# Cross-attention over 16 sequences: a step's weighted values in one block, a new order of units, and two norm chains up front

**Profile.** One profiled execution on the slowest core, in us unless ns is written; L12 is line 12 of the kernel. 1 busy time (PEld: TensorE's weight loads), 2 busy tenths in 40 slices (PEclk: granted clock), 3 DMA queues, 4 the chain that ended last, 5 costly groups with the idle time before them and its releaser, 6 DMA issues.

```text
span 524.5 us, 14758 instructions
## 1 busy us (share of the span) xinstructions
PE 493.9 (94%) x6461; PEld 428.3 (82%) x6461; DVE 353.2 (67%) x627; ACT 289.5 (55%) x453; POOL 95.8 (18%) x71
## 2 busy tenths in 40 slices
PE   8985999989999998899989998999999989998978
PEld 7965988878887887788878887888888878896768
DVE  5468327977798777596948486777575675755563
ACT  4506357464847474646546484748383846546630
POOL 0000003121313131222213120313131222212310
PEclk9996999999999999999999999999999999998989
DMA  8990210333242404225140503021212142010012
GB/s 264 326 315 7 87 58 1 117 91 120 62 134 74 134 19 126 55 67 172 58 122 7 163 18 109 17 90 37 88 38 88 38 135 67 2 54 1 3 53 64
DMA packets 32505, 45.67 MB, mean 87 GB/s; under 512 B 6264, under 2 KB 24616, under 8 KB 32440
## 3 DMA queue, kind: packets, MB, share of 16 engines
q1 hardware_dynamic: 32440, 44.72, 28.2%
HBM read 40.63 MB, written 4.07 MB: 85 GB/s over the span
## 4 chain that ended last, share of the span: by engine, by line
PE 56%; DVE 19%; DMA 12%; issue 4%; POOL 4%; SPq 3%; ACT 2%; POOLq 0%; DVEq 0%
PE ps_w L347 13%; PE ps_w L348 11%; PE ps_w L349 11%; PE ps_s L483 6%; DVE probs L1031 5%; PE ps_av L503 4%; DMA ctx_sb<-in_ctx 4%; PE ps_av L514 4%; POOL maxima L863 4%; DVE stats L874 3%; DMA std_bc<-std_scratch 3%; DVE maxima L1026 2%; DVE maxima L1022 2%; DMA out_columns_dram<-x_all 2%; DVE kT L1016 2%
## 5 line engine op out<-in xcount | busy, mean ns | idle before, releaser
L863 POOL PARTITION_ALL_REDUCE maxima<-maxima x64 | 94.8, 1481 | 387.3 <-DVE maxima L1026 387.3
L723 ACT ACTIVATE probs<-ps_s,key_all 128x400 f32<-128x400 f32 x180 | 110.1, 681 | 32.8 <-PE ps_s L483 31.1
L730 ACT ACTIVATE probs<-probs 128x1200 f32<-128x1200 f32 x60 | 72.4, 1207 | 62.3 <-DVE probs L1031 62.3
L1031 DVE TENSOR_TENSOR probs<-probs,maxima 128x1200 f32<-128x1200 f32 x60 | 84.2, 1403 | 21.4 <-POOL maxima L863 21.4
L483 PEld LDWEIGHTS ps_s<-q_sb,kT 32*128 32x128 f32 x1536 | 49.2, 185 | 17.9 <-issue 11.8
L483 PE MATMUL ps_s<-q_sb,kT 32*128 32x100 f32 x1536 | 59.9, 283 | 2.0 <-ACT probs L723 1.5
L1016 DVE SCALAR_TENSOR_TENSOR kT<-std_bc,kv_bias,ps_w 128x361 f32<-128x361 f32 x60 | 35.0, 588 | 20.2 <-PE ps_w L349 15.6
L1022 DVE TENSOR_TENSOR maxima<-probs 128x400 f32<-128x400 f32 x60 | 34.0, 567 | 21.1 <-ACT probs L723 21.1
L347 PE MATMUL ps_w<-wqh,wkh 128*128 128x362 f32 x128 | 43.5, 340 | 1.0 <-issue 1.0
L739 ACT COPY attn_all<-ps_av 128x500 f32<-128x500 f32 x15 | 8.6, 576 | 61.4 <-PE ps_av L514 61.4
L349 PE MATMUL ps_w<-wqh,wkl 128*128 128x362 f32 x128 | 42.0, 328 | 0.3 <-issue 0.3
(11 more groups left out here) (166 smaller groups left out, 958.8 us busy)
## 6 DMA issues: line engine op xcount, KB each, us to landing
cT<-in_ctxT SPq DMA_DIRECT2D x16, 722.0 KB, 4.4
ctx_sb<-in_ctx SPq DMA_DIRECT2D x16, 512.0 KB, 4.1
ctx_sb<-in_ctx SPq DMA_DIRECT2D x16, 210.0 KB, 4.9
std_bc<-std_scratch SPq DMA_DIRECT2D x16, 192.0 KB, 4.7
recip_bc<-recip_scratch SPq DMA_DIRECT2D x60, 50.0 KB, 2.0
v_all<-in_xT SPq DMA_DIRECT2D x3, 800.0 KB, 11.4
x_all<-in_xT SPq DMA_DIRECT2D x12, 200.0 KB, 3.9
out_columns_dram<-x_all SPq DMA_DIRECT2D x12, 200.0 KB, 3.0
```

The lines of the kernel that those rows point to most:

```text
L723: nc.scalar.activation(probs_of(b)[:, g, c].rearrange("p (j t) -> p j t", j=HG), ps_s[:, :, c * T:(c + 1) * T], ACT.Identity, bias=key_all ...
L730: nc.scalar.activation(probs_of(b)[:, g], probs_of(b)[:, g], ACT.Exp, scale=scale).then_inc(probs_ready, 1)
L863: nc.gpsimd.partition_all_reduce(rowmax[:, g % 2], colmax[:, g % 2], P, bass.bass_isa.ReduceOp.max).then_inc(rowmax_ready, 1)
L1031: nc.vector.tensor_tensor(probs_of(b)[:, g], probs_of(b)[:, g], rowmax[:, g % 2:g % 2 + 1].to_broadcast([P, SC, GT]), ALU.subtract).then_i ...
```

**Old kernel.**

| | before |
|---|---|
| median of 3 runs | 526.51 us (525.08 to 530.67) |
| profiled execution, its own time | 526.22 us |
| its span | 524.5 us |
| TensorE busy | 493.9 us (94%) |
| VectorE busy | 353.2 us (67%) |
| ScalarE busy | 289.5 us (55%) |
| GpSimd busy | 95.8 us (18%) |
| mean granted TensorE clock | 0.983 |

**Reference program.**

```python
# x (16, 100, 512); ctx_2048 (16, 361, 512); 16 heads of 32; the mask is all true
a = layer_norm(audio_kv) * gamma + beta
Q = heads(hidden_states @ Wq.T); K = heads(a @ Wk.T); V = heads(a @ Wv.T)
scores = where(mask, Q @ K.T * scale, -inf)
out = softmax(scores) @ V
return hidden_states + tanh(gate) * (merge_heads(out) @ Wo.T)
```

**Change tried.** The order of TensorE's units in a step changes, all weighted values and the probability sums stand in one block at its end, the PSUM banks of K, V and the output pieces are dealt out anew, the context for the projections is loaded in halves, statistics of sequences 3 and 4 and their norm chain move into the prologue, and the orders of VectorE, ScalarE and SyncE follow.

```diff
-NORM_GROUPS = [(0, 3, -1), (3, 2, 0), (5, 3, 2), (8, 4, 5), (12, 4, 9)]
-STATS_STEP = [-1, -1, -1, 0, 0, 1, 2, 2, 3, 4, 5, 5, 6, 7, 8, 9]
+NORM_GROUPS = [(0, 3, -1), (3, 2, -1), (5, 3, 2), (8, 3, 5), (11, 3, 8), (14, 2, 10)]
+STATS_STEP = [-1, -1, -1, -1, -1, 0, 1, 2, 3, 4, 5, 6, 7, 8, 9, 10]
...
-        out_bank = ps_w[:, 1]
+        out_bank = ps_w[:, 0]
...
-            return ps_s[:, g] if b == 0 else ps_w[:, (0, 1, 0, 2)[g]]
+            return ps_s[:, g] if b == 0 else ps_w[:, g % 2]
...
-            return ps_w[:, c] if b == 0 else ps_w[:, 2 - c]
+            if b == 0:
+                return ps_w[:, c]
+            return ps_w[:, 1 if b == LAST and c == 1 else 2]
...
 # TensorE, prologue
                     elif i == 2 and k == 1:
                         weight_sums(1)
-                    elif i == 2 and k == 3:
+                    elif i == QN - 1 and k == 1:
                         weight_mean(1)
-                    elif i == QN - 1 and k == 0:
-                        pe.wait_ge(ident_ready, 2)
-                        std_transpose(0, ps_s[:, 0])
...
             for g in range(G):
                 k_projection(0, g)
+                if g == 1:
+                    pe.wait_ge(ident_ready, 2)
+                    pe.wait_ge(q_kept, G * QN)
+                    std_transpose(0, ps_av)
...
 # TensorE, a step
                 scores(b, 0)
+                v_projection(n, 0)
+                scores(b, 1)
                 k_projection(n, 0)
                 k_projection(n, 1)
...
-                scores(b, 1)
-                v_projection(n, 0)
                 scores(b, 2)
+                v_projection(n, 1)
+                scores(b, 3)
                 k_projection(n, 2)
-                scores(b, 3)
-                values(b, 0)
-                values(b, 1)
-                v_projection(n, 1)
                 k_projection(n, 3)
+                v_projection(n, 2)
...
-                v_projection(n, 2)
...
                     out_projection(b - QB)
-                values(b, 2)
-                values(b, 3)
+                for g in range(G):
+                    values(b, g)
                 probability_sums(b)
...
 # VectorE, prologue
-            layer_norm_stats(0)
             split_xT_lo(2, 0)
             split_xT_lo(2, 1)
-            layer_norm_stats(1)
+            layer_norm_stats(0)
             split_xT_lo(2, 2)
             split_xT_lo(2, 3)
+            centre(0, 0)
+            centre(0, 1)
+            split_centred_lo(0, 0)
...
+            layer_norm_stats(1)
+            split_xT_lo(3, 2)
+            split_xT_lo(3, 3)
             layer_norm_stats(2)
             norm_factors(0)
...
             for g in range(G):
                 keep_k(0, g)
+            layer_norm_stats(3)
+            layer_norm_stats(4)
+            norm_factors(1)
+            dve.wait_ge(gate_ready, 1)
             for k in range(DC):
-                keep_nT_lo(1, k)
-            dve.wait_ge(gate_ready, 1)
+                dve.wait_ge(wo_hi, k + 1)
+                nc.vector.scalar_tensor_tensor(wol[:, k], wo_raw[:, k], gate_sb[:, 1:2], woh[:, k],
+                                               ALU.mult, ALU.subtract).then_inc(wo_lo, 1)
...
 # VectorE, a step
                 column_maximum(b, 0)
-                keep_k(n, 0)
-                keep_k(n, 1)
+                keep_nT_lo(b + 2, 0)
+                keep_nT_lo(b + 2, 1)
                 shift(b, 0)
                 column_maximum(b, 1)
                 if b >= 1:
                     scale_attn(b - 1)
+                keep_k(n, 0)
                 shift(b, 1)
+                keep_k(n, 1)
                 column_maximum(b, 2)
-                keep_k(n, 2)
...
+                keep_k(n, 2)
+                keep_k(n, 3)
+                shift(b, 3)
...
 # VectorE, tail
             column_maximum(LAST, 1)
+            invert_sums(b)
             shift(LAST, 1)
             column_maximum(LAST, 2)
-            invert_sums(b)
...
+            scale_attn(b)
             finish_out(PIECES - 1)
-            scale_attn(b)
```

More of the change, by code:

```diff
@@ L146, in xattn_program, with piece_bank @@
         bias_bank = ps_s[:, 0]
-        out_bank = ps_w[:, 1]
+        out_bank = ps_w[:, 0]
+        def piece_bank(u):
+            return ps_w[:, 1] if u == PIECES - 1 else out_bank
         last_probs = q_sb[:, :, 0:SC * GT].rearrange("p g (c n) -> p g c n", c=SC)
@@ L170, in xattn_program @@
         xT_in = [sem("xT_in0"), sem("xT_in1")]
-        ctx_in, cT_in = [sem("ctx_in0"), sem("ctx_in1")], sem("cT_in")
+        ctx_in, cT_in = [sem("ctx_in0"), sem("ctx_in1")], [sem("cT_in0"), sem("cT_in1")]
         x_in, x_last_in = [sem("x_in0"), sem("x_in1")], sem("x_last_in")
@@ L219, in load_ctx, with load_cT @@
                 sp.dma_start(ctx_sb[0:S_LAST, b % 2, SC - 1], ctx[b, (SC - 1) * P:S]).then_inc(ctx_in[b % 2], 16)
-            def load_cT(b):
+            def load_cT(b, half):
+                k0 = half * DC // 2
                 if b >= 1:
-                    sp.wait_ge(nT_lo, DC * b)
-                sp.dma_start(cT[:], ctxT[b].rearrange("(k p) s -> p k s", p=P)).then_inc(cT_in, 16)
+                    sp.wait_ge(nT_lo, DC * (b - 1) + k0 + DC // 2)
+                sp.dma_start(cT[:, k0:k0 + DC // 2], ctxT[b, k0 * P:(k0 + DC // 2) * P].rearrange("(k p) s -> p k s", p=P)
+                             ).then_inc(cT_in[half], 16)
             def load_xT(i):
@@ L291, in _ @@
             sp.dma_start(wv_raw, weights(wvT)).then_inc(wv_in, 16)
-            load_cT(0)
+            load_cT(0, 0)
+            load_cT(0, 1)
+            load_xT(3)
             load_ctx(2)
-            load_xT(3)
             sp.dma_start(wo_raw, weights(woT)).then_inc(wo_in, 16)
@@ L297, in _ @@
             load_ctx(4)
+            load_cT(1, 0)
+            load_cT(1, 1)
             write_std(0)
@@ L300, in _ @@
             spread_std(1)
-            load_cT(1)
-            load_cT(2)
-            next_ctx = 5
+            load_cT(2, 0)
+            load_cT(2, 1)
+            load_ctx(5)
+            load_ctx(6)
+            next_ctx = 7
             for b in range(B):
@@ L308, in _ @@
                     spread_recips(b - 1)
+                if b + 3 < B:
+                    load_cT(b + 3, 0)
+                if b == QB - 1:
+                    sp.wait_ge(ob_ready, 1)
+                if b >= QB - 1 and b - QB + 1 < PIECES:
+                    load_x(b - QB + 1)
                 for i, (_, _, at) in enumerate(NORM_GROUPS):
@@ L312, in _ @@
                 if b + 3 < B:
-                    load_cT(b + 3)
+                    load_cT(b + 3, 1)
+                if b + 2 < B:
+                    spread_std(b + 2)
                 while next_ctx < B and STATS_STEP[next_ctx - 2] <= b:
@@ L317, in _ @@
                     next_ctx += 1
[L318 to L323, removed]
                 if b == B - 4:
@@ L328, in _ @@
                                  ).then_inc(x_last_in, 16)
-                if b >= QB:
+                if QB <= b < LAST - 1:
                     store(b - QB)
-                    if b - QB + 2 < PIECES:
-                        load_x(b - QB + 2)
+            store(PIECES - 2)
+            store(PIECES - 1)
             for m in range(DC):
@@ L433, in k_projection @@
                         pe.wait_ge(bias_ready, 1)
-                    elif g == 2:
+                    elif g == G - 1:
                         pe.wait_ge(centred, 2 * DC)
                 elif g == 0:
-                    pe.wait_ge(v_kept, SC * b)
-                elif g == 1:
+                    pe.wait_ge(k_kept, G * b - 1)
                     if b == 2:
@@ L443, in k_projection @@
                         pe.wait_ge(out_ready, b - QB - 1)
[L444 to L447, removed]
+                elif g == 1:
+                    pe.wait_ge(k_kept, G * b)
+                else:
+                    pe.wait_ge(k_kept, G * b + g - 1)
                 for k in range(DC):
@@ L461, in v_projection @@
                 elif c == 0:
-                    pe.wait_ge(k_kept, G * b if b < LAST else G * B)
+                    pe.wait_ge(nT_lo, DC * (b + 1))
+                    pe.wait_ge(v_kept, SC * b)
+                elif b == LAST and c == 1:
+                    pe.wait_ge(k_kept, G * B)
+                elif b == LAST:
+                    pe.wait_ge(v_kept, SC * b + 1)
                 else:
-                    pe.wait_ge(k_kept, G * b + c + 1)
+                    pe.wait_ge(v_kept, SC * b + c)
                 for k in range(DC):
@@ L492, in values @@
                     if b == 0:
-                        pe.wait_ge(q_kept, G * QN)
+                        pe.wait_ge(std_kept, 1)
                     else:
@@ L523, in last_values @@
                     pe.wait_ge(attn_kept, LAST)
-                elif g == G - 1:
-                    pe.wait_ge(out_ready, PIECES)
+                elif g >= 2:
+                    pe.wait_ge(out_ready, PIECES - 4 + g)
                 for c in range(SC):
```

(158 more changed lines are left out.)

1 line of the change is left out of this document (removed).

**After the run.** Change in run time: -4.3%.

The changed kernel takes 505.8 us (median of 4 runs, 504.74 to 507.1) where the kernel before took 528.59 us beside it (525.08 to 531.99): a ratio of 0.957, with a 95% interval of 0.9493 to 0.9648. The forecast was 515 us with a range from 507 to 523; the kernel is faster than that range.

What follows compares the result with a forecast made beforehand. The prediction took TensorE, busy 94% of the span, to bound the kernel, with only its waits to win. Prologue 6 to 7 us, steps 0 to 13 net 3 to 4 and tail 2 made about 12 us: 515 us, range 507 to 523.

Steps and rivals of the forecast that it cites:

- The prologue's mechanism: Prologue: centring the weights ahead of the statistics and asking for the value weights' mean later gives 6 to 7 us back.
- the price of VectorE's extra work in step 0: Step 0: about 10 us more VectorE work ahead of the first column maximum, about 4 us of it expected to show.
- The later request for the mean: Prologue: asking later for the value weights' mean, which waited 7.7 us, as part of the 6 to 7 us gain.
- 379 us for fourteen steps without waits: Steps 0 to 13: about 379 us without waits in place of 386.9, so some 8 us are waiting.
- the forecast's reason: Steps 0 to 13: part of some 8 us waiting is early standard deviations, spread only after a context load awaiting statistics.
- The single block of weighted values: Steps 0 to 13: single blocks switch TensorE's tile shape no less often than before; no gain was counted for them.
- the forecast's 2 us: Tail, 62.6 us before: inverting the sums one group earlier should give 2 us.
- The way to a slower kernel: VectorE's 10 us show fully in step 0, every step waits half a microsecond or more: about 531 us; slower chance 0.09.

**Why the kernel got faster by more than was forecast.**

The forecast added 6 to 7 us in the prologue, 3 to 4 in steps 0 to 13 and 2 in the tail. The profile gave 9.3, 5.7 and 4.9. The prologue's mechanism was right, and the steps' as far as the traces show; what failed are three terms of the sum: the low clock behind the prologue's wait was left out (2.4 us), the price of VectorE's extra work in step 0 was put at 4 us and was 0.8, and in the tail the forecast looked at VectorE, while ScalarE's order, worth 3.7 us, was not in the sum.

**The main cause**, with 9.3 of the 19.9 us by which the profiled span is shorter, is that TensorE no longer waits in the prologue for VectorE. Before, VectorE took the statistics of three sequences and a norm chain before it centred the key weights, and the third of these statistics waited for a context load until 33.45 us. Behind the centring stood the split of the last block of x, so TensorE stood still for 7.7 us. With only the statistics of sequences 1 and 2 and the chain put back ahead of the centring, the changed kernel took 515.5 us in place of 505.8, and TensorE waited 8.1 us in the prologue in place of 1.2.

**The prologue: mechanism right, size wrong.** 6 to 7 us were expected from a wait of 7.7 us; it gave 9.3 us. The wait itself shrank by 6.5 us, from 7.7 to 1.2. Nearly all the rest is the clock: the kernel before ran slowly behind the wait. Its timeline around the wait:

```profile
36.32 0.34 PE L347 MATMUL ps_av<-nTh,wqh 128*128 128x400 f32 x1
36.50 0.34 PE L348 MATMUL ps_av<-nTl,wqh 128*128 128x400 f32 x1
...
44.71 2.08 PE L374 MATMUL ps_s<-x_all,maxima 128*128 128x512 f32 x2 [7.68 <-ACT x_all L686]
...
47.25 0.54 PE L349 MATMUL ps_w<-nTh,wql 128*128 128x400 f32 x1
47.58 0.54 PE L347 MATMUL ps_w<-nTh,wqh 128*128 128x400 f32 x1
```

and its windows behind the prologue's wait and behind two waits of the tail:

```profile
44.00:46.00 2.00, 1.29 (x3) 0.77 (x3) 1.59 (x4) 2.00 (x6) 0.00 (x0) 0.50 0.00 0
46.00:50.00 4.00, 4.00 (x13) 3.46 (x13) 3.22 (x5) 2.32 (x5) 0.00 (x0) 0.55 0.00 0
...
475.00:485.60 10.60, 9.59 (x96) 7.27 (x96) 4.99 (x7) 6.57 (x11) 2.94 (x2) 0.84 0.00 0
...
507.00:512.00 5.00, 4.85 (x63) 4.42 (x64) 3.52 (x9) 0.55 (x2) 0.00 (x0) 0.66 0.01 3
```

Ahead of the wait products of 400 columns start 0.18 us apart, behind it 0.33 us apart, at a granted clock of 0.50 to 0.55, which is the level of 1.2 GHz in place of 2.4. TensorE is busy for 1.29 us of the first window (the wait ends inside it) and for all of the second, so the shortfall is 1.29 x 0.50 + 4 x 0.45 = 2.4 us. 6.5 + 2.4 is 8.9 of the 9.3 us that came back; the last 0.4 us was not taken apart. The same sum holds where the wait was put back: with VectorE's statistics and chain ahead of the centring, the wait grew by 6.9 us, the low clock behind it makes 2.0, and the first scores came 8.85 us later. The Trainium skill (TensorE: Matmul & The Clock Gate, "Part 1: The HAM clock gate") says that an idle array falls to 1.2 GHz; the trace agrees, with 0.50 behind the 7.7 us of idling. The forecast counted waits by their own length and left out what comes behind them.

**The later request for the mean was the wrong half of that step.** The row of the wait names ScalarE's copy of the value weights' column sums, and the forecast counted on asking later for the mean that is made from it. With the mean asked for as early as before, the changed kernel took 506.27 us, no more than without. What the row named only stood last in a queue that VectorE held up. What was missed instead is the load order: with the context of sequence 2 loaded ahead of the last block of x, the kernel took 511.62 us, and TensorE waited 3.8 us.

**The steps: right in kind, one term mis-sized.** The forecast took 4 us off for some 10 us of VectorE's work that now stands ahead of step 0's first column maximum. Step 0 grew by 0.8 us. It is longer than the steps behind it in both kernels, because TensorE does some 16 more products in it, those of the output's bias. Step 0 before, then steps 0 and 1 of the changed kernel:

```profile
74.99:101.81 26.82, 26.82 (x390) 22.52 (x389) 20.49 (x32) 16.69 (x25) 5.92 (x4) 1.00 0.10 29
```

```profile
65.73:93.35 27.62, 26.95 (x390) 22.62 (x389) 21.44 (x41) 17.24 (x27) 6.02 (x4) 1.00 0.29 87
93.35:118.15 24.80, 24.80 (x374) 21.41 (x373) 18.66 (x29) 15.58 (x23) 5.96 (x4) 1.00 0.24 71
```

The forecast also wrote 379 us for fourteen steps without waits. The rows it went by (27.8 us for each of the last six steps, 2.2 us for an output piece, which four steps lack) make 380.7 us, 6 us below the 386.9 and not 8. Even that is no floor, for those six steps had waits in them: steps without a wait took 24.8 us without and 27.0 us with an output piece in the changed kernel, which with the 2 us of step 0's own products makes an estimate of 371 us.

The 3.3 us of steps 0 to 3 were won in step 1 (27.2 to 24.8 us) and step 3 (26.3 to 24.9). The trace of the kernel before fits the forecast's reason: in steps 1 to 3 VectorE waited three times for the spread of the inverse standard deviations, and in the changed kernel not once (the longest of these waits, in step 2, cost TensorE next to nothing). Total, times, longest:

```profile
DVE kT L1016 <- DMA std_bc<-std_scratch: 3.8, 3, 1.8
```

No run isolates this wait. With the second chain put back into step 0, steps 0 to 3 took 105.4 us, against 102.0 with it up front, but the loss fell on step 1 alone (29.2 us), where VectorE's statistics waited 3.2 us for their context. The 2.4 us of steps 4 to 13 were not isolated by a run either. The trace of the kernel before shows two waits of 1.4 us there, in steps 8 and 12, for VectorE's split of the attention ahead of an output piece, and none of them is left in the changed kernel; but other kernels whose program is the same in these steps took between 277.8 and 283.1 us for them, against 279.1 in the changed kernel, so 2.4 us is less than that spread. The spread is taken up in the last section.

**The single block of weighted values does nothing in a step,** as expected: split again as before, the kernel took 506.33 us.

**The tail: 2 us expected, 4.9 found, and largely from an order that the forecast did not name.** It looked at VectorE inverting sequence 14's sums one group of the softmax earlier. The inversions came earlier by more than that one place in VectorE's program; they stand at the end of a longer chain. The inversions (start, length, idle time before), before and after:

```profile
496.29 0.77 DVE L1039 RECIPROCAL recips<-attn_all 128x100 f32<-128x100 f32 x1
```

```profile
474.51 0.78 DVE L1070 RECIPROCAL recips<-attn_all 128x100 f32<-128x100 f32 x1 [0.57 <-ACT attn_all L758]
```

That is 34.4 us into the tail before and 27.6 us after, 6.8 us earlier, where one group of the softmax takes about 4.4. ScalarE now copies the first scores of sequence 15 ahead of the last exponential of sequence 14, and with it TensorE comes to the second scores earlier. With that exponential alone taken first again, VectorE's new place for the inversions kept, they started 31.9 us into the tail, the tail took 61.4 us in place of 57.7, and TensorE waited 5.3 us for the copy; with the order of all three engines put back it took 65.6 us. No run puts back the place of the inversions alone, so whether the forecast's 2 us lie in it stays open, as does how the rest of the tail's order divides between TensorE and VectorE.

What the clock did to the tail is not shown. Before, it was 0.84 from 475 to 485.6 us and 0.66 from 507 to 512 us, a shortfall of 1.7 us each, against 0.99 over the whole tail after. But a shortfall costs its full length only where TensorE does not wait again behind it. With the exponential taken first, the clock stood at 0.50 behind the wait of 5.3 us, and the tail still grew by no more than that wait did (3.7 and 3.8 us), since later waits became shorter:

```profile
479.20:482.40 3.20, 3.20 (x65) 3.02 (x68) 1.03 (x2) 2.04 (x4) 1.47 (x1) 0.50 0.03 8
```

**The way to a slower kernel did not come about.** VectorE's extra work cost step 0 0.8 us (27.6 us against 26.8 before), not 10, and steps without waits did not get longer for their last exponentials (27.1 us with an output piece before, 27.0 to 27.1 after).

**What to carry to other kernels.**

Price a long wait of TensorE with the stretch behind it: look up the granted clock and the distance of the products there, and add the shortfall, as far as TensorE does not wait again soon behind it. The operation that a wait names can be the last in a queue; follow its engine back to where that engine itself waited, here for a load that nothing near the wait needed. Where engines run their programs in order, put work whose result is wanted late behind work that another engine wants next, and load in the same order.

**What the runs showed of the hardware that was not expected.**

TensorE waits in steps 7 to 9 of the changed kernel for nothing that the profile names ("issue"), a microsecond or two in the middle of a block of scores, and in some executions the clock falls behind such a wait. The kernel before has waits without a name too, of 1.0 to 1.6 us ahead of projections in steps 4, 5, 7 and 8, and its clock stood at 1.00 over steps 4 to 13. Step 7 in the changed kernel, as a window, and then step 7 in the kernel with the second chain back in step 0:

```profile
249.46:278.33 28.87, 27.33 (x388) 23.78 (x384) 19.17 (x29) 16.16 (x24) 5.95 (x4) 1.00 0.29 81
```

```profile
254.48:284.88 30.40, 28.86 (x389) 24.87 (x385) 19.36 (x29) 16.03 (x24) 5.95 (x4) 0.94 0.26 79
```

The timeline of the second, behind its wait:

```profile
256.94 0.41 PE L497 MATMUL ps_s<-q_sb,kT 32*128 32x100 f32 x2 [1.54 <-issue]
...
258.31 0.63 PE L364 MATMUL ps_w<-wvh,nTl 128*128 128x512 f32 x1
258.73 0.63 PE L362 MATMUL ps_w<-wvh,nTh 128*128 128x512 f32 x1
...
260.95 0.39 PE L362 MATMUL ps_w<-wvh,nTh 128*128 128x512 f32 x1
261.18 0.39 PE L363 MATMUL ps_w<-wvl,nTh 128*128 128x512 f32 x1
```

After 1.54 us without a product, products of 512 columns start 0.42 us apart, and later 0.23 us apart. In that kernel the three steps 7 to 9 took 30.4, 30.0 and 30.4 us at a granted clock of 0.94 each; in the changed kernel only step 8 had 0.94 (30.9 us), and steps 7 and 9 had 1.00 (28.9 and 28.5 us), where steps 5, 6, 10 and 11, without such a wait, took 27.0 to 27.1. So with a wait of 1.5 us step 7 was 1.9 us longer than those in one execution and 3.4 us longer in another. Three such stretches in place of one are most of the 4.0 us by which steps 4 to 13 of that kernel were longer. The waits of 1.2 and 1.5 us in the changed kernel's prologue and tail left the clock at 1.00. What makes the "issue" waits, and what decides whether the clock falls behind a short one, stays open.
